# Graph attention: the read-out's stationary side in two halves of 64 columns, and a new order of the loads at the stage's end

## What was changed

In the read-out each matmul becomes two: the stationary side has 64 columns instead of 128, and the two halves write partitions 0 to 63 and 64 to 127 of the same PSUM bank, one after the other. The moving side and the result are the same. On SyncE's list the reloads of tiles 12 and 13 now come first, then the activations of group 0, the reloads of tiles 14 and 15, the stores of tiles 8 to 11, then the context and the mask of group 0, and the stores of tiles 12 to 15.

```diff
-            for dst, src, done in load_first_b(w, io, x_mid, b_loads):
-                sp.dma_start(dst, src).then_inc(done, 16)
+            first_x, *first_rest = load_first_b(w, io, x_mid, b_loads)
             for p in range(NP):
                 reload(TILES - NP + p, p)
+                if p == 1:
+                    sp.dma_start(first_x[0], first_x[1]).then_inc(first_x[2], 16)
             for p in range(NP):
                 store(TILES - 2 * NP + p, p)
+            for dst, src, done in first_rest:
+                sp.dma_start(dst, src).then_inc(done, 16)
             for t in range(TILES - NP, TILES):
                 store(t, t % NP)
...
                         for j in range(2):
-                            mm = pe.matmul(ps[:, XR, out], att[:, p % 2, 2 * b + j, half * P:(half + 1) * P], xv_n[:, p % 2, 2 * b + j, :],
-                                           start=(j == 0), stop=(j == 1))
+                            for side in range(2):
+                                cols = slice(half * P + side * S, half * P + (side + 1) * S)
+                                mm = pe.matmul(ps[side * S:(side + 1) * S, XR, out], att[:, p % 2, 2 * b + j, cols], xv_n[:, p % 2, 2 * b + j, :],
+                                               start=(j == 0), stop=(j == 1))
```

## The computation

```python
def L0(x, y, w_qk, w_v, b_v, w_t, b_t):            # x, y: 32 x 64 x 256
    x_q = einsum('oc,bcn->bno', w_qk, y)
    x_k = einsum('oc,bcn->bon', w_qk, x)
    x_v = einsum('oc,bcn->bon', w_v, x) + b_v[None, :, None]
    energy = einsum('bnc,bcm->bnm', x_q, x_k)      # 256 x 256
    attention = softmax(energy, axis=-1)
    attention = attention / (1e-07 + attention.sum(axis=1, keepdims=True))
    x_r = einsum('bcn,bnm->bcm', x_v, attention)   # the read-out
    x_r = relu(einsum('oc,bcn->bon', w_t, x - x_r) + b_t[None, :, None])
    return x + x_r
x = L0(x, ctx, ...); x = L1(x, ctx, ...); x = L2(x, ctx, ...); return L3(x, ctx, ...)
```

## Baseline

| | before |
|---|---|
| time, median of 3 runs | 1119.14 us |
| the profiled execution's own time | 1118.52 us |
| its span | 1116.7 us |
| TensorE matmuls (PE) busy | 1027.3 us, 92% of the span, 9056 instructions |
| TensorE weight loads (PEld) busy | 706.8 us, 63% |
| VectorE (DVE) / ScalarE (ACT) / GpSimd (POOL) busy | 772.5 / 518.2 / 436.2 us |
| mean granted TensorE clock | 0.969 of full speed |

### Its profile

How to read it: one execution, slowest core, us unless ns; L and a number is a source line. 1 busy time by engine, 2 the same in 40 slices (tenths; PEclk the granted TensorE clock), 3 DMA queues, 4 the chain that set the end, 5 groups by cost and what they waited for, 6 DMA issues and landing times. The chain is left out here.

```text
span 1116.7 us, 23755 instructions
## 1 busy us (share of the span) xinstructions
PE 1027.3 (92%) x9056; PEld 706.8 (63%) x9056; DVE 772.5 (69%) x1517; ACT 518.2 (46%) x996; POOL 436.2 (39%) x387
## 2 busy tenths in 40 slices
PE   6988889999999999999999999988986889989966
PEld 5876666677777777777777778674463453644524
DVE  3655979766756866756756757753458898897964
ACT  4644354572572572573572572551321534414331
POOL 2111544443433443433433433431417527265250
PEclk9989989999999999999999999998998999999998
DMA  8230100001002002103001001210010010010100
GB/s 268 62 100 29 45 1 26 21 2 45 21 2 82 21 2 87 39 2 115 25 2 45 21 2 39 84 49 19 1 39 22 1 38 22 0 38 3 38 1 19
DMA packets 38006, 41.14 MB, mean 37 GB/s; under 512 B 8641, under 2 KB 33537, under 8 KB 37649
## 3 DMA queue, kind: packets, MB, share of 16 engines
q1 hardware_dynamic: 37776, 39.54, 11.1%
q0 software_dynamic: 128, 0.10, 0.1%
HBM read 31.25 MB, written 8.39 MB: 35 GB/s over the span
## 5 line engine op out<-in xcount | busy, mean ns | idle before, releaser
L2092 POOL TENSOR_TENSOR c_rs<-c_st,head_area 128x512 f32<-128x512 f32 x64 | 84.6, 1351 | 96.1 <-DVE c_st L2629 95.3
L787 POOL TENSOR_TENSOR head_area<-head_area,b_self_add 128x1024 f32<-128x1024 f32 x32 | 75.8, 2369 | 114.9 <-DVE head_area L1366 114.9
L787 POOL TENSOR_TENSOR head_area<-head_area 128x1024 f32<-128x1024 f32 x32 | 77.2, 2411 | 77.7 <-DVE head_area L1366 77.7
L1039 PE MATMUL ps<-b_hT_mlp,wl 128*128 128x512 f32 x224 | 107.2, 606 | 0.0
L1373 DVE TENSOR_REDUCE b_neg_max<-head_area 128x16 f32<-128x1024 f32 x64 | 77.5, 1212 | 34.1 <-POOL head_area L787 34.0
L1053 PE MATMUL ps<-w,b_act_g 128*128 128x256 f32 x448 | 100.9, 381 | 0.0
L1208 ACT ACTIVATE head_area<-head_area 128x1024 f32<-128x1024 f32 x64 | 67.9, 1061 | 63.0 <-DVE head_area L1378 62.9
L1213 ACT ACTIVATE head_area<-ps 128x512 f32<-128x512 f32 x128 | 69.8, 601 | 54.4 <-PE ps L986 54.4
L1053 PEld LDWEIGHTS ps<-w,b_act_g 128*128 128x128 f32 x448 | 83.5, 190 | 11.6 <-issue 1.0
L792 POOL TENSOR_TENSOR b_rstd<-b_var,minus_half 128x1 f32<-128x1 f32 x63 | 40.9, 649 | 122.4 <-DVE b_var L1402 121.9
L870 PE MATMUL ps<-head_area,wl 128*128 128x512 f32 x176 | 83.9, 605 | 3.1 <-issue 1.8
(11 more groups left out here) (262 smaller groups left out, 2163.2 us busy)
## 6 DMA issues: line engine op xcount, KB each, us to landing
head_area<-x_mid SPq DMA_DIRECT2D x9, 512.0 KB, 3.8
wl<-in_wl SPq DMA_DIRECT2D x4, 1024.0 KB, 6.7
head_area<-in_ctxT SPq DMA_DIRECT2D x8, 512.0 KB, 3.5
x_mid<-b_x_out SPq DMA_DIRECT2D x8, 512.0 KB, 3.6
area<-in_wc SPq DMA_DIRECT2D x1, 2336.0 KB, 8.3
a_x_in<-in_x SPq DMA_DIRECT2D x16, 128.0 KB, 2.9
a_y_in<-in_ctx SPq DMA_DIRECT2D x16, 128.0 KB, 3.4
w<-in_w SPq DMA_DIRECT2D x2, 1024.0 KB, 10.0
```

The source lines that it names most:

```text
L787: pool.tensor_tensor(t, t, m.unsqueeze(1).broadcast_to([P, NH, S]), ALU.add).then_inc(add_ok, 1)
L1039: mm = pe.matmul(ps[:, YB + j % 2, :], weight("w1", k, j * P, (j + 1) * P), hT_mlp[:, k, :], start=(k == 0), stop=(k == NC - 1))
L2092: pool.tensor_tensor(rs[:, i % BUFS, :], st[:, i % 3, :], rF[:, i // RS, :], ALU.mult).then_inc(rs_ok, 1)
```

## Timing with the edit

The kernel now needs 1.0% less time.

The changed kernel took 1107.82 us (median of 4 runs, 1106.62 to 1112.12) beside 1120.06 us for the kernel before in the same rounds (4 runs): ratio 0.9898, 95% interval 0.9863 to 0.9932. The profiled execution took 1112.12 us.

A forecast was written before the change was run, and what follows sets the result against it. TensorE was taken to bound the graph attention loop; about 6 us from the order of loads and 5 to 9 from the read-out, 11 to 15 less a few, about 12, gave 1107 us, 1100 to 1114 in 8 of 10 cases.

The forecast's parts named there:

- TensorE is the bound in the loop: Graph attention loop, 30 to 40 us: TensorE's matmuls busy all 10 us; its savings shorten the step if other engines' chains fit.
- The wait for tile 12 goes: Projection of tile 12: reload put ahead of the next layers' first loads removes about 6 of 6.46 us.
- Nearly in time: Tile 12's reload, put ahead of the next layers' loads, should land nearly in time, as the loop's reloads do.
- The activations land before their use: Next layers' first loads, now later: activations still land before use; context and mask are wanted only after 105 us.
- Two halves side by side run at 35 to 45 ns: Read-out, 65 moving columns: 64-column matmuls take 35 to 45 ns each, 32 of them 1.1 to 1.45 us.
- 0.3 to 0.6 us less per step: Read-out in the loop: 0.3 to 0.6 us saved per step, over about 15 steps 5 to 9 us.
- A few us are lost where the next layers begin: A few us of the gain may be lost to ScalarE's exponentials' chain or where the next layers begin.
- The way to a slower time: Read-out halves don't overlap in one bank, 109 ns each: 1.74 us more in 15 steps, 1139 us; chance of slower 0.03.
- The sum of the forecast: Order of loads and read-out together: 11 to 15 us, a few possibly lost, so about 12 us.

## Afterwards

### Why the prediction was right

The forecast was 1107 us, and the kernel took 1107.82 us, 0.9898 of the time before. **The main cause is a shorter pipeline of the first layer, in two independent parts. From the start of its fourth read-out to that of its last output projection (mix_out) it went from 73.58 to 62.50 us: the new order of loads alone takes 5.58 us from this interval, the read-out in two column halves side by side alone takes 4.98 us.** Each part was run by itself: with the order alone the kernel took 1114.25 us (ratio 0.9944), with the halves alone 1112.13 us (0.9908), with both, in the same rounds, 1105.6 us (0.9853) beside 1122.1 us before.

- *TensorE is the bound in the loop, so what it saves is saved from the step.* Right. Its matmuls are busy 10.00 of 10 us from 30 to 40 us before and after, and the step fell from 5.00 to 4.50 us.
- *The wait for tile 12 goes, with the stretch at the lower clock behind it: about 6 of 6.46 us.* Right, a little less. The context of the tile was issued at 60.85 instead of 64.23 us, its wait fell from 4.28 to 1.07 us, and the two matmuls behind it took 0.70 instead of 1.22 us. The step with the tile fell from 11.46 to 5.64 us, 5.82 us less, against a step that is itself 0.50 shorter, so 1.14 us of the 6.46 are left. "Nearly in time" was the right word: the reload is still issued only after a store that ends SyncE's loop, and the shorter the steps, the longer the wait (0.80 us with the order alone and steps of 5.00 us, 1.07 and 1.21 us with both and steps of 4.50 us).
- *The activations land before their use, and the context and the mask are wanted only later.* Right: the context was issued at 79.31 us, and no wait of TensorE for it shows in the trace.
- *Two halves side by side run at 35 to 45 ns.* 34 ns: the 64-column matmul with 34 moving columns, at 35 ns elsewhere in the kernel, was the better guide for 65 columns than a line drawn to the one with 128. That the halves overlap is shown by taking the overlap away: with the 16 matmuls of one half ahead of the 16 of the other the same 32 took 57 ns each, 1.84 us per tile, more than the 1.74 us of the 16 wide ones, and the interval grew by 8.16 us. The trace shows the overlap itself: with the halves alternating, the matmuls start in pairs, 6 to 7 ns apart, and a pair follows the other after 58 ns. Two of the matmuls with 34 moving columns take 58 ns as well, from one start to the next but one, so at these widths it is the 64-column stationary side that sets the pace, and not the moving columns. The Trainium skill, in "TensorE: Matmul & The Clock Gate" (section "LDWEIGHTS (loading the stationary operand)"), lets the load's time grow with the number of columns, at columns / 1.2 in ns; worked out from it, an estimate for 128 and 64 columns is 107 and 53 ns. The traces agree, with a pace of 109 ns for wide stationary sides and 57 ns for narrow ones in turn. The same page of the Trainium skill (section "Why this matters for your kernels", row on small-M matmuls) has matmuls whose outputs lie in distinct column groups run at the same time, and 34 beside 57 ns bears it out.
- *0.3 to 0.6 us less per step, 5 to 9 us over 15 steps.* 0.50 us per step, inside the range, but fewer steps kept all of it. The read-out itself lost 0.66 us (1.74 to 1.08), and about 0.15 us came back at its two ends: it starts 0.31 us after the turn-back instead of 0.22, and what follows mix_out starts 0.63 us after mix_out instead of 0.57. The thirteen read-outs from the fourth on would give 6.5 us. The later ones give back 0.78 us, where mix_out now waits 0.40, 0.18 and 0.20 us for VectorE's difference, which the longer read-out had hidden. With the halves alone the step of tile 12 did not get shorter either (11.76 instead of 11.46 us, with a wait of 5.46 instead of 4.28), so twelve times 0.50 less 0.78 and 0.30 us make 4.9 of the 4.98 us.
- *A few us are lost where the next layers begin.* So it came out in the traces, by about 3 us, and not by a wait. The three traces without the overlapping read-out (before, the order alone, the sides in turn) come to the fourth group of matmuls of the MLP's second half (line 1053 of the kernel before) 234.9, 235.2 and 235.3 us after the first score matmul; the three with it (both traces of the whole change, the halves alone) after 238.1, 238.1 and 237.5 us. The granted clock goes with it: over the first 20 us from the first score matmul it is 0.92, 0.91 and 0.91 in the first three and 0.68, 0.74 and 0.74 in the others. TensorE's long waits at this place are the same before and after (2.38 us ahead of the first scores, 2.73 us ahead of the first transposes of probabilities). Why the clock is lower there after the shorter read-outs stays open; no run isolates it.
- *The way to a slower time, that the halves don't overlap in one bank, at 109 ns each.* It did not happen: they overlap in the same bank. Even one side after the other they take 57 and not 109 ns, so matmuls without overlap would have cost 0.25 us per step (5.25 against 5.00) and not 1.74. The kernel with the sides in turn is still ahead of the one before, 0.9967, and has the new order of loads, which alone gave 0.9944.

The sum of the forecast, 11 to 15 us less a few, thus stood on terms that each measured near its estimate, at or just under the lower end: 5.58 of about 6 us, 4.98 of 5 to 9, and 11.08 us for the whole, in an interval that leaves out the first three read-outs. That the time came within 1 us of the forecast is in part luck. It fell by 12.24 us in the first rounds and by 16.5 in the later ones (1122.1 to 1105.6), while the spans of the two traces fell by 6.4 and 10.7 us; no trace shows what the other executions gained beyond that. The parts of the time that are not in the sum move too: the wait for tile 4's input at the start was 1.39 us in the trace before, 3.33 us in the first trace after, and absent in the second, where the fourth read-out started 2.68 us sooner. The times of the kernel before itself range from 1114.03 to 1127.7 us.

### What to carry to other kernels

The matmuls with 65 moving columns were paced by their stationary side here (109 ns for 128 columns, 57 for 64). Where a kernel has such matmuls, try to cut the stationary side into two halves that write different halves of PSUM's partitions, and issue the two next to each other (1.08 us per tile); issued one half after the other they gave nothing here (1.84 against 1.74 us per tile). When one queue carries both the loads that the pipeline needs next and those of a later stage, order them by the moment of their use. Here 1152 KB of early loads (512, 512 and 128 KB) ahead of one tile's reload cost 5.6 us.

### What the runs showed of the hardware

- The pace of 32-bit matmuls with 65 moving columns: 109 ns with 128 stationary columns, 57 ns with 64 columns of one side in turn, 34 ns with the two sides alternating.
- The duration of a single matmul tells nothing of this: its median is 222 ns in both narrow orders. The starts show the pace: alternating, the matmuls start in pairs 6 to 7 ns apart and the pairs 58 ns apart; in turn, they start singly, 58 ns apart. At the lower clock, behind the wait of 3.33 us, a read-out of alternating halves took 1.89 us instead of 1.08.
- Waits of TensorE for data of 4.28 and 5.46 us were followed at once by matmuls at 1.2 GHz (1.22 us for two that take 0.70 us otherwise), and the wait of 3.33 us by such matmuls 1.1 us after its end; waits of 0.80, 1.07, 1.21 and 1.39 us were not. So the long wait cost more than its length: with the order of loads alone the step of tile 12 got 5.58 us shorter (11.46 to 5.88) for 3.48 us less waiting.
